# Group 0's convolutions ahead of the time steps and the routing, which go between the units; the first burst of exponents in group 5; the attention weights split in the second half

### What does this kernel compute?

```python
x = L0_attn_input_states                       # (4, 256, 256)
xn = _layernorm(x, axis=-1)
s = _L0_attn_ref(xn, ...)                      # state space layer: 64 heads of 64, 8 groups of 128, chunks of 32
g = _silu(_L0_ffn_ref(xn, ...))                # 32 experts of rank 16, the top two weighted
x = x + s * g
xn = _layernorm(x, axis=-1)
s = _L1_attn_ref(xn, ...)                      # attention, 16 heads of 16
g = _silu(_L1_ffn_ref(xn, ...))
return x + s * g

# in _L0_attn_ref
proj = input_states @ in_proj_w.T              # gate, hidden, B and C of each group, time steps
yc = conv(h_BC, 4 taps); h_BC = silu(yc + conv_b)
dt2 = softplus(dt + dt_bias); A = -exp(A_log)
L = exp(_segsum(A_c))                          # exponents of sums of A * dt2 inside a chunk
Gm = einsum('bcihn,bcjhn->bcijh', C_c, B_c)    # one for each of the 8 groups
M = Gm * L; Yd = M @ hid_c                     # and Yoff, D_res, gate, norm, out_proj

# in _L0_ffn_ref
sc = h @ Wr.T; _, idx = top_k(sc, 2); g = softmax(sc) * m; g = g / (g.sum() + 1e-08)
hU = einsum('bth,shr->btsr', h, U); out = einsum('bts,btsr,srh->bth', g, hU, V)
aw = sigmoid(attr @ Wa[0]); return out * (0.9 + 0.2 * (g @ aw))
```

### What does the change do?

The four units of group 0 now run as soon as their projections are there, with the routing's first part, the first steps and the rest of the time steps between them. The rest of the routing goes between the units of group 1, the carried parts of the logarithms between those of group 3. The burst of eight segments and their exponents goes into group 5. The experts' work on tile t moves one group later. The sum of attributes for the experts' gate becomes one matmul in place of a product and a sum on VectorE, and its inputs, with the experts' weights, are loaded after the first two groups' weights. GpSimd makes the next group's high half after two units in place of three, and scales the output weights one group later. The attention weights are split on GpSimd and VectorE in the second pass of the main loop, and `wv` has a tile of its own.

```diff
@@ -355,10 +360,6 @@
                 sp_.dma_start(dst[:, :], t_in[name].partition_broadcast(P)).then_inc(const_in, 16)
             sp_.dma_start(dtr[:, :, 0:HEADS], win_dram[:, :, INTER + CONV:PROJ]).then_inc(const_in, 16)
             sp_.dma_start(dtr[:, :, HEADS:HEADS + EXPERTS], t_in["w_router"].rearrange("(k p) s -> p k s", p=P)).then_inc(const_in, 16)
-            sp_.dma_start(w_a[:, :], t_in["w_a"].partition_broadcast(P)).then_inc(moe_in, 16)
-            sp_.dma_start(attr.rearrange("p a b -> p (a b)"), t_in["attr"].partition_broadcast(P)).then_inc(moe_in, 16)
-            sp_.dma_start(w_u.rearrange("p (k s) -> p k s", k=KE), t_in["w_u"].rearrange("(k p) s -> p k s", p=P)).then_inc(moe_in, 16)
-            sp_.dma_start(w_v, t_in["w_v"].rearrange("(k p) e -> p k e", p=P)).then_inc(moe_in, 16)
...
                 if g == 1:
+                    sp_.dma_start(w_a, t_in["w_a"]).then_inc(moe_in, 16)
+                    sp_.dma_start(attr_t, t_in["attr"]).then_inc(moe_in, 16)
+                    sp_.dma_start(w_u.rearrange("p (k s) -> p k s", k=KE), t_in["w_u"].rearrange("(k p) s -> p k s", p=P)).then_inc(moe_in, 16)
+                    sp_.dma_start(w_v, t_in["w_v"].rearrange("(k p) e -> p k e", p=P)).then_inc(moe_in, 16)
                     sp_.dma_start(through, t_in["through"]).then_inc(through_in, 16)
...
+            def stack_parts():
+
+                sp_.wait_ge(adt_step, 4)
+                sp_.wait_ge(parts_ready, 1)
+                for r in range(4):
+                    for part in range(4):
+                        src = adt3[32 * r:32 * r + 32, part, :, :] if part < 3 else log_parts[32 * r:32 * r + 32, :, :]
+                        sp_.dma_start(stacked[32 * part:32 * part + 32, r, :, :], src).then_inc(stacked_in, 16)
 
...
+                    if s == 0 and isinstance(j, int) and j == 0:
+                        stack_parts()
...
+            for g in range(GROUPS):
+                w = g + 2
+                for u in range(2):
+                    add_far(g, u)
+                if g == 1:
+                    adt_parts(0)
+                pool.wait_ge(bcp_done, 4 * (w - 1))
+                hi_part(w % 4, w % 2, 32 * (w // 4 + 1))
+                for u in range(2, 4):
+                    add_far(g, u)
+                if g == 1:
+                    adt_parts(1)
+                if g >= 1:
+                    scale_out(g - 1)
+
+            pool.wait_ge(g_ready, 4)
+            pool.wait_ge(exp_done, 8)
+            m_build(0, 0, 0, 0, 0, 0)
+            scale_out(7)
             pool.wait_ge(g_ready, GROUPS)
-            pool.wait_ge(exp_done, 8)
-            pool.wait_ge(attn16, 5)
             pool.wait_ge(hug_ready, TT)
-            m_build(0, 0, 0, 0, 0, 0)
...
+                    if half == 1 and isinstance(j, int) and not last:
+                        if q == 0:
+                            attn_high(2 * blk)
+                            attn_high(2 * blk + 1)
+                        elif blk == 1:
+                            attn_high(4)
...
+            bc_outer_taps(0, 0)
+            bc_outer_taps(0, 1)
+            act.wait_ge(dve_step, 2)
+            act.activation(sp[1], sp[0], ACT.Abs).then_inc(act_step, 1)
+            act.wait_ge(act_step, 2)
+            act.activation(sp[1], sp[1], ACT.Exp, scale=-1.0).then_inc(act_step, 1)
+            act.wait_ge(const_in, 16 * 15)
+            act.activation(a_row[:, :], a_row[:, :], ACT.Exp).then_inc(act_step, 1)
+            bc_outer_taps(0, 2)
+            act.wait_ge(route_exp, 1)
+            act.activation(pe_, pe_, ACT.Exp).then_inc(act_step, 1)
+            act.wait_ge(aw_done, 1)
+            act.activation(aw[:, :], bank[6][:, 0:EXPERTS], ACT.Exp, scale=-1.0).then_inc(act_step, 1)
+            bc_outer_taps(0, 3)
+            act.wait_ge(dve_step, 3)
+            act.activation(decay[:, :, :], sp[2], ACT.Ln).then_inc(act_step, 1)
+
+            def carried_decay():
+
+                act.wait_ge(total_done, 1)
+                act.activation(decay[:, :, :], bank[5][:, :], ACT.Exp).then_inc(log_step, 1)
+                act.wait_ge(log_step, 1)
+                act.activation(decay[:, :, :], decay[:, :, :], ACT.Ln, bias=ones[:, 0:1]).then_inc(log_ready, 1)
+
+            bc_silu_of(0, 0)
+            bc_silu_of(0, 1)
+            for g in range(1, GROUPS + 1):
+                for u in range(4):
+                    if g < GROUPS:
+                        bc_outer_taps(g, u)
+                    if u < 2:
+                        bc_silu_of(g - 1, u + 2)
+                    elif g < GROUPS and g != 5:
+                        bc_silu_of(g, u - 2)
+                    if u == 0 and g >= 4:
+                        expert_gate(g - 3)
+                    if u == 1 and g >= 2:
+                        expert_turned(g - 2)
+                    if (g, u) == (3, 2):
+                        expert_gate(0)
+                    if (g, u) == (2, 3):
+                        carried_decay()
+                    if (g, u) == (5, 2):
+                        exps(0, 0, 4)
+                    if (g, u) == (5, 3):
+                        exps(0, 4, 8)
+                        bc_silu_of(5, 0)
+                        bc_silu_of(5, 1)
+                    if g == GROUPS and u == 1:
+                        act.wait_ge(bc_silu, 4 * GROUPS - 1)
+                        first_tap(0, 0)
+                g_blocks(g - 1)
+            expert_gate(GROUPS - 2)
+            expert_turned(GROUPS - 1)
+            expert_gate(GROUPS - 1)
+            silu_hidden(0)
...
+            def route_first():
+
+                dve.wait_ge(sc_done, 1)
+                link(dve.tensor_scalar(sc, bank[7][:, 0:TT * EXPERTS].rearrange("p (t s) -> p t s", t=TT), UNSCALE, None, ALU.mult))
+                for t in range(TT):
+                    last = dve.max(top[:, t, :], sc[:, t, :])
+                link(last)
+                dve.tensor_tensor(pe_, sc, top[:, :, 0:1].broadcast_to([P, TT, EXPERTS]), ALU.subtract).then_inc(route_exp, 1)
+                for t in range(TT):
...
+            def steps_first():
+
+                dve.wait_ge(act_step, 3)
+                dve.tensor_scalar(sp[2], sp[1], 1.0, None, ALU.add).then_inc(dve_step, 1)
+                dve.wait_ge(dve_step, 3)
+                link(dve.tensor_scalar(adt[:, :, :], sp[2], -1.0, 1e-30, ALU.add, ALU.max))
+
+            def steps_rest():
+
+                link(dve.reciprocal(dts[:, :, :], adt[:, :, :]))
+                link(dve.tensor_tensor(dts[:, :, :], dts[:, :, :], sp[1], ALU.mult))
+                dve.wait_ge(act_step, 7)
+                link(dve.tensor_tensor(dts[:, :, :], dts[:, :, :], decay[:, :, :], ALU.mult))
+                link(dve.tensor_scalar(adt[:, :, :], sp[2], 1.0, None, ALU.is_equal))
+                link(dve.tensor_tensor(adt[:, :, :], adt[:, :, :], sp[1], ALU.mult))
+                link(dve.tensor_tensor(dts[:, :, :], dts[:, :, :], adt[:, :, :], ALU.add))
...
+            def carried_parts(n):
+
+                if n == 0:
+                    dve.wait_ge(log_ready, 1)
+                    link(dve.tensor_copy(head_part, decay[:, :, :]))
+                    link(dve.scalar_tensor_tensor(decay[:, :, :], head_part, part_of[:, 0:1], decay[:, :, :], ALU.mult, ALU.add))
...
+            def route_rest(n):
+
+                if n == 0:
+                    dve.wait_ge(act_step, 6)
+                    link(dve.tensor_scalar(aw[:, :], aw[:, :], 1.0, None, ALU.add))
+                    link(dve.reciprocal(aw[:, :], aw[:, :]))
...
                     tile = INTER // P + (u // 2) * GROUPS + g
                     for ins in conv(cv[u], bank[u][:, :], lambda k: conv_w[:, tile, k:k + 1], bc_near, TAPS - 1):
                         link(ins)
-                    if u == 2:
-                        weigh_experts(g)
-                    if u == 3 and g >= 3:
-                        attn_lo(g - 3)
+                    if g == 0:
+                        if u == 1:
+                            route_first()
+                        if u == 2:
+                            steps_first()
+                        if u == 3:
+                            steps_rest()
+                            dve.wait_ge(moe_in, 16 * 4)
+                            split(wu16[:, 0, :, :].rearrange("p k c -> p (k c)"), wu16[:, 1, :, :].rearrange("p k c -> p (k c)"), w_u)\
+                                .then_inc(early16, 1)
+                    if g == 1 and u < 3:
+                        route_rest(u)
+                    if g == 3 and u in (1, 2):
+                        carried_parts(u - 1)
+                    if u == (3 if g == 1 else 2) and g >= 1:
+                        weigh_experts(g - 1)
+            weigh_experts(GROUPS - 1)
 
...
+                    if half == 1 and isinstance(j, int) and not last and s >= 2:
+                        attn_lo(s - 2)
+                    if half == 1 and last and s < 3:
+                        attn_lo(s + 2)
...
+            def route_scores():
```

(139 more changed lines are left out.)

172 lines of the change are left out of this document (51 added, 121 removed).

### Where does the old version spend its time?

The page is one execution under the profiler, slowest core; times in us unless marked ns, Lnnn a source line. Parts: engine busy times, 40 slices in busy tenths (PEclk is TensorE's granted clock), DMA queues, the critical chain, the costliest instruction groups (busy, mean ns, idle before and its releaser), DMA issues.

```text
span 766.7 us, 17541 instructions
## 1 busy us (share of the span) xinstructions
PE 664.5 (87%) x6815; PEld 428.4 (56%) x6815; DVE 532.5 (69%) x843; ACT 348.1 (45%) x599; POOL 366.9 (48%) x294
## 2 busy tenths in 40 slices
PE   2426999689999999999999999995677999999996
PEld 2203555446666566665666666664445666666654
DVE  5994767467778677865666666666764779587686
ACT  1337888455444644446444444444514334243231
POOL 1533777867878487754565546521002204123050
PEclk9856999999999999999999999997987999999999
DMA  6911110073444435421333233224000000000000
GB/s 197 351 47 38 29 29 16 2 177 89 121 117 119 110 98 130 117 56 43 83 69 76 63 84 69 75 51 165 1 1 1 1 2 1 15 2 15 1 2 27
DMA packets 112561, 51.52 MB, mean 67 GB/s; under 512 B 73073, under 2 KB 102513, under 8 KB 112497
## 3 DMA queue, kind: packets, MB, share of 16 engines
q1 hardware_dynamic: 112496, 50.61, 25.1%
HBM read 32.24 MB, written 9.44 MB: 54 GB/s over the span
## 4 chain that ended last, share of the span: by engine, by line
PE 66%; DVE 14%; POOL 8%; ACT 5%; SPq 2%; issue 2%; DMA 1%; DVEq 0%; POOLq 0%; ACTq 0%
PE bank L1310 31%; PE bank L1500 13%; POOL area L514 5%; PE bank L1479 5%; PE bank L1619 3%; PE bank L1452 3%; DVE area L1011 3%; PE bank L1600 3%; PE bank L1567 2%; PE bank L1583 2%; POOL big L538 2%; DVE area L1192 2%; DVE wt L897 1%; PE bank L1608 1%; DVE area L1173 1%
## 5 line engine op out<-in xcount | busy, mean ns | idle before, releaser
L1011 DVE SCALAR_TENSOR_TENSOR area<-bank,conv_w_sb,area 128x510 f32<-128x510 f32 (+2 forms) x256 | 190.1, 745 | 39.7 <-ACT area L683 15.8
L519 POOL TENSOR_TENSOR ssq<-ssq,area 128x512 f32<-128x512 f32 x64 | 84.3, 1317 | 128.1 <-ACT area L742 127.6
L1500 PE MATMUL bank<-big,area 128*128 128x256 f32 (+1 forms) x512 | 121.5, 380 | 0.8 <-DVE area L1058 0.8
L1044 DVE COPY area<-bank 128x512 f32<-128x512 f32 x64 | 44.3, 692 | 98.1 <-PE bank L1452 98.1
L1500 PEld LDWEIGHTS bank<-big,area 128*128 128x128 f32 x512 | 92.4, 190 | 11.5 <-DVE area L1058 1.0
L1310 PE MATMUL bank<-xh,area 128*128 128x256 f16 (+1 forms) x384 | 93.0, 317 | 2.4 <-DVE area L1142 1.1
L1310 PE MATMUL bank<-xh,wt 128*128 128x512 f16 x256 | 86.9, 388 | 4.2 <-DVE area L1011 3.6
L736 ACT ACTIVATE area<-area 128x512 f32<-128x512 f32 x64 | 40.3, 630 | 106.1 <-DVE area L1011 106.1
L727 ACT ACTIVATE area<-bank,conv_b_sb,conv_w_sb 128x512 f32<-128x512 f32 x64 | 49.8, 778 | 85.1 <-PE bank L1310 85.1
L1310 PE MATMUL bank<-xh,wring 128*128 128x512 f16 x256 | 82.0, 380 | 0.1
L602 POOL TENSOR_TENSOR late<-late 128x512 bf16<-128x512 bf16 x4 | 4.6, 1153 | 133.7 <-DVE late L1162 133.7
(11 more groups left out here) (217 smaller groups left out, 1282.4 us busy)
## 6 DMA issues: line engine op xcount, KB each, us to landing
wring<-w_in_dram SPq DMA_DIRECT2D x80, 128.0 KB, 2.5
area<-area SPq DMA_DIRECT2D x128, 64.0 KB, 2.3
wring<-kept_dram SPq DMA_DIRECT2D x32, 256.0 KB, 2.6
big<-w_out_dram SPq DMA_DIRECT2D x1, 4096.0 KB, 17.5
kept_dram<-wt SPq DMA_DIRECT2D x16, 256.0 KB, 2.1
kept_dram<-area SPq DMA_DIRECT2D x16, 256.0 KB, 2.1
x_sb<-x_dram SPq DMA_DIRECT2D x2, 512.0 KB, 4.5
big<-w_gate_dram SPq DMA_DIRECT2D x1, 1024.0 KB, 5.0
```

The source lines that it names most:

```text
L519: pool.tensor_tensor(ssq[:, half, :], ssq[:, half, :], sq[s % 2], ALU.add).then_inc(ssq_done, 1)
L1011: ins = dve.scalar_tensor_tensor(d[:, :, k:SEQ], s[:, :, 0:SEQ - k], w(TAPS - 1 - k), d[:, :, k:SEQ], ALU.mult, ALU.add)
L1044: dve.tensor_copy(hT[s % 2], bank[2][:, :].rearrange("p (t c) -> p t c", t=HT)).then_inc(hT_ready, 1)
L1500: last = pe.matmul(bank[6 + t // 2][:, (t % 2) * EMB:(t % 2 + 1) * EMB], yg[s % 2][:, t * P:(t + 1) * P], w, start=False, stop=False, skip ...
```

### How long did it take before?

| | |
|---|---|
| Time, median of 3 | 769.53 us (768.22 to 770.65) |
| Profiled execution | 768.58 us, span 766.7 us |
| TensorE matmul busy | 664.5 us (87%) |
| VectorE busy | 532.5 us (69%) |
| ScalarE busy | 348.1 us (45%) |
| GpSimd busy | 366.9 us (48%) |
| Chain that ended last | PE 66%, DVE 14%, POOL 8%, ACT 5% |

### Faster or slower?

Run time went down by 1.1%.

The kernel after takes 762.2 us (median of 8, 757.43 to 765.23) against 769.57 us before (median of 8, 767.12 to 774.15). The ratio is 0.9894, 95% interval 0.9859 to 0.9928. The profiled execution took 760.93 us, span 758.9 us.

The account below looks back on a forecast made before the run. Up to 155 us, a serial front, then eight groups chained through VectorE, GpSimd and TensorE. Group 1 at 63, 58 us for groups 2 to 7, plus decay and burst: 131 for 146.5, 15 us less; 754.5 us, range 747 to 763.

Parts of the forecast that it names:

- Group 0 ahead of the steps: In front, VectorE counts; about 13 of its 27 us move or vanish, group 0 with the steps ends near 49 us.
- A steady group at TensorE's pace: In groups 2 to 7, a group costs no less than TensorE's share, about 9.6 us in place of 10.4.
- what groups 2 to 7 cost when the moved work stands among them: Groups 2 to 7 take 58 us, plus decay and burst, ending at 131 us in place of 146.5.
- the decay with its table loads: In group 2, the carried decay with table loads of 1.28 us adds 3 to 4 us on ScalarE.
- the burst: In group 5, eight exponents at 0.55 us and two table loads add some 6 us, as ScalarE has no room.
- the 1 to 2 us that it names behind the groups: Way into the main loop may lose another 1 us; the second pass's attention split costs 0 to 1 us.
- The split in the second pass: The attention split fits into the second pass, which TensorE bounds, at a cost of 0 to 1 us.
- The way to a slower kernel that the prediction named: Burst and decay stall all engines, groups 1 to 7 take 13 us each, split delays second pass: 775 us; slower 0.03.

### Why was the prediction right in its time and wrong in its account?

The prediction gave 754.5 us (747 to 763); measured were 762.2 us. The time fell in the range, 0.8 us inside its upper end, and to the forecast side, by 7.4 us and not 15. That it fell inside is luck: the whole gain was put down to the reordering, which earned nothing that can be measured, and what earned it was put at nothing or at a cost of 0 to 1 us.

**Main cause of the measured gain.** It is not the reordering that gives the change its name. The kernel before with only the attention split moved to the second pass, the first loads reordered and the experts' gate made by one matmul took 763.2 us, ratio 0.9908 (0.9874 to 0.9942), where the whole change has 0.9894 (0.9859 to 0.9928). The split alone gave 0.9950, loads and gate alone 0.9966. The reordering's own share, 0.9894 against 0.9908, cannot be told from nothing; the intervals leave room for some 4 us either way. Against the kernel with these two side parts, the whole change ends group 1 18.8 us earlier (61.6 against 80.4) and needs 19.7 us more for groups 2 to 7 (79.8 against 60.1). The split earned 1.9 us in front and 1.9 in groups 2 to 7: GpSimd's last far tap had taken 1.64 us in place of 1.26 beside VectorE's low part, and a cast on VectorE 2.47 us in place of 0.20 beside GpSimd's high part.

**Group 0 ahead of the steps: the times held, and the place of the taps earned nothing.** The prediction had VectorE count in front, the steps and group 0 end near 49 us and group 1 at 63; VectorE ended the steps and the experts' split at 47.1 and group 1 ended at 61.6. But with the four units put behind the steps again and all else as after, the kernel took 761.1 us, and group 1 ended at 62.5 us. VectorE is what counts in front, and it has the same work in either order. Of the 22.9 us lead at group 1 (84.5 to 61.6), 4.1 come with the two side parts. The rest is the burst, the decay and their waits, which had only moved: with both put back in front of that kernel, group 1 ended at 82.6 us, 20.1 later.

**A steady group at TensorE's pace held.** Forecast were 9.6 us in place of 10.4. Groups 4 and 7 took 9.85 us, with TensorE busy in all of it. The prediction named TensorE's share as the floor and did not see what made the 10.4: with the split alone gone from them, groups 3 to 7 take 10.0 us.

**The step that failed: what groups 2 to 7 cost when the moved work stands among them.** Over steady groups the prediction added 3 to 4 us for the decay with its table loads and some 6 us for the burst, the sum of ScalarE's own work, and nothing for the rest of the routing in group 1; so it had the groups end at 131 us. The three cost 20.7 us, and the groups ended at 141.4. Group 3, with the decay, took 6.1 us over a steady group; with the decay and the burst back in front it took none. The burst cost 9.8 us in groups 5 and 6 (8.1 to 11.0 in the kernels that leave it as it is). Group 2 took 4.8 us more (3.2 to 4.8), and this is not the decay: with the decay in front group 2 still took 14.1 us. There TensorE idles 8.9 us until VectorE has finished the routing and weighed the experts' first tile, and starts the transpose 0.7 us ahead of group 1's end, where it has 4.1 us of lead in a steady group; behind the wait a pair of 512 column matmuls takes 1.06 us and not 0.59, the 1.2 GHz level, and the granted clock of group 2 is 0.81. That the lost lead and the clock make group 2's excess is read from these rows; a kernel with the transpose one projection later kept 7.6 us of the wait and took 13.3 us for group 2, so it does not test it.

Of the burst, the table loads are not it: with silu in place of the exponential, which leaves the exponentials and their tables out, groups 5 and 6 took 28.3 us, and 27.8 to 30.7 in four kernels with the burst as it is. Nor is it one badly placed projection: moved ahead of two segments it made group 5 3.3 us shorter and group 6 1.9 us longer. What the trace shows is a chain: each segment waits for the exponential of an earlier one, each exponential for its place behind ScalarE's taps, and everything behind the segments in TensorE's order waits with them. The granted clock stood at 0.84 in group 5. No run took this chain apart, so how much of the 9.8 us it makes stays open.

**The parts of the reordering seem to work against each other.** By single traces, group 7 ends at 140.5 us with the two side parts alone. It ends at 146.0 (in that kernel's slowest execution) with the rest of the routing in group 1, the experts one group later and GpSimd's new order added, at 139.3 with the burst and the decay moved as well, and at 141.4 with group 0's units ahead. The times do not show these steps (ratios 0.9908, 0.9883, 0.9879 and 0.9894), so whether the move of the burst and the decay earned something stays open.

**The sum.** The terms of the prediction add up to less gain than it states. Eight exponents of 0.55 us and two table loads of 1.28 are 7.0 us and not some 6, and the 1 to 2 us that it names behind the groups are not in the 15. With them the time is 755 to 757 us.

**The split in the second pass costs nothing that shows, as forecast, and its gain was left out.** From group 7's end to the end of the span it is 620.2 us before, 617.5 after, 618.6 with both side parts, 622.3 with the split alone and 625.3 with loads and gate alone, where no split stands in that pass; the spread is not ordered by the split. With the split back in the first stage the ratio to before was 0.9942, 3.7 us more than after. The prediction counted only what the split adds to the second pass. It also left out that group 0's weights, no longer behind the experts' in the queue, would let GpSimd start at 13.6 us in place of 19.3.

**The way to a slower kernel that the prediction named** (burst and decay stall all engines, groups 1 to 7 at 13 us each, 775 us) came true in four of groups 2 to 7, with 13.8 to 16.0 us; groups 4 and 7 stayed at TensorE's pace, group 1 took 23.3 us with the routing in it, and the second pass was not held up.

### What carries over to other kernels?

Before work is moved out of a serial front into a steady stage, ask who waits there, and not how busy its engine is: here a ping-pong of two engines cost 9.8 us where ScalarE's own part of it was 7.0, and a wait for another engine's late result cost a group its lead. Look at the front's own price for the same work, because only the difference is gained; here it was 18.8 us against 19.7. When a change has many parts, try the plain ones alone first: an order of loads, a product given to an idle engine and a split taken off two engines that disturb each other made the gain that the large reordering seemed to make.

### What did the runs show of the hardware?

VectorE can be held for as long as GpSimd's instruction lasts. In the kernel before, a cast of 64 columns on VectorE, beside GpSimd's high part of the attention weights (timeline by engine):

```profile
42.46 2.47 DVE L971 CAST area<-area 128x64 f32<-128x64 uint32 x1
...
41.27 3.60 POOL L523 TENSOR_TENSOR wqk<-xn,w_scale 128x2048 f16<-128x2048 f32 x1 [1.52 <-DMA bo_sb<-bo_dram]
```

The cast ends at 44.93 us, GpSimd's instruction at 44.87. In the kernel with both side parts, where that instruction is gone, the same cast takes 0.18 us. With loads and gate alone VectorE reaches the cast 3.2 us earlier and meets GpSimd's instruction with another pair, 4.16 us for what takes 0.76 in the kernel with both parts:

```profile
39.24 0.18 DVE L971 CAST area<-area 128x64 f32<-128x64 uint32 x1
39.45 4.16 DVE L973 TENSOR_TENSOR area<-expert_no,area 128x256 f32<-128x256 f32 x2
```

and from GpSimd's timeline of the same kernel:

```profile
39.52 3.82 POOL L525 TENSOR_TENSOR wqk<-xn,w_scale 128x2048 f16<-128x2048 f32 x1 [0.49 <-DMA bo_sb<-bo_dram]
```

So part of the earlier start was given back: group 0's taps start at 52.6 us with loads and gate alone and at 50.7 with both parts. Of the 3.4 us only 1.9 show there, as VectorE with both parts waits 2.64 us for the decay's logarithm from ScalarE instead. The Trainium skill, SBUF — State Buffer, section "Who interferes with whom", has VectorE and GpSimd share one pair of ports as an exclusive lock and not as a split of bandwidth; a cast that ends 0.06 us after GpSimd's instruction agrees with that.

A load of ScalarE's tables takes 1.28 us in every row, and where the next activation waits for nothing else it starts 0.01 to 0.02 us behind the load (104.94 plus 1.28, then 106.24 in the kernel after). The Trainium skill, ScalarE activation tables: per-element evaluation and per-set limits, section "What a function is on this engine", puts functions of different sets one load of 1283 ns apart, and the trace agrees.
